# Layer 0 of a two-layer attention kernel: a pair's operand loads ordered before the loop's branch, and a loop of two batches a turn

## What was changed

SyncE's orders at the start of a pair (the second half of the keys, then the operands of the next pair) become a function, `begin_pair`. For the first pair of a batch it is called at the end of step 31 of the batch before, before the branch, with the same waits. The spreading of the gate goes, in all but the first batch, from step 7 to step 8, behind the operands of that pair. On GpSimd the total of step 11 goes behind that step's first sum of probabilities. On all five engines the loop of six turns with one batch becomes one of three turns with two; ScalarE's preload of the activation table stays once per turn. VectorE's and GpSimd's loops are changed like those shown.

```diff
@@ -384,17 +384,22 @@
                         load_first_operands(mb + 1 + (u + 1) // PAIRS, nxt, mb * 448 + 1344 if nxt == 0 else None)
                         load_second_queries(nxt)
 
+                def begin_pair(kind, mb, s):
+                    if not (kind == "first" and s == 0):
+                        wait(sp, t_ps, mb * 2 * S + 2 * S + 2 * s)
+                        load_second_keys(s // NT, 1)
+                    first_operands(kind, mb, s)
+
                 def step(kind, mb, s):
                     u, t = s // NT, s % NT
                     it = mb * PAIRS + PAIRS + u
                     nxt = (u + 1) % PAIRS
                     prev = evicted(kind, s)
                     late = kind == "first" and s <= NT
-                    if t == 0 and not (kind == "first" and s == 0):
-                        wait(sp, t_ps, mb * 2 * S + 2 * S + 2 * s)
-                        load_second_keys(u, 1)
-                    if t == 0 and not late:
-                        first_operands(kind, mb, s)
+                    if t == 0 and s and not late:
+                        begin_pair(kind, mb, s)
+                    if kind == "full" and s == 8:
+                        spread_gate(mb + 2)
                     if prev and prev[0] == "qk":
                         q = prev[1]
                         store_qk(mb, q)
@@ -428,7 +433,7 @@
                                 sp.wait_ge(fin_ok, mb * UNITS + g * CC + CC)
                                 store_y(mb, g)
                     if kind != "last":
-                        if s == 7:
+                        if s == 7 and kind == "first":
                             spread_gate(mb + 2)
                         if s == 4:
                             sp.wait_ge(v_ps, mb * NT + 2 * NT)
@@ -455,6 +460,9 @@
                                      wsplit[:].rearrange("p h n -> p (h n)").bitcast(F32)).then_inc(ws_out, 16)
                         if ahead(kind, u):
                             sp.dma_start(wr[:], w_raw[one(it + 1)].rearrange("o p n -> (o p) n")).then_inc(wr_in, 16)
+
+                    if s == S - 1 and kind != "last":
+                        begin_pair("full", mb + 1, 0)
 
                 for i in range(2):
                     sp.sem_inc(qd_out[i], 1)
@@ -498,9 +506,10 @@
                 load_maxima(0, 0)
                 for s in range(S):
                     step("first", -1, s)
-                with sp.Fori(0, B - 2) as mb:
-                    for s in range(S):
-                        step("full", mb, s)
+                with sp.Fori(0, (B - 2) // 2) as twice:
+                    for mb in (twice * 2, twice * 2 + 1):
+                        for s in range(S):
+                            step("full", mb, s)
                 for s in range(S):
                     step("last", B - 2, s)
                 spread_inverse(B * PAIRS - 1)
@@ -1026,10 +1036,11 @@
                 maxima_rows(0)
                 for s in range(S):
                     step("first", -1, s)
-                with act.Fori(0, B - 2) as mb:
+                with act.Fori(0, (B - 2) // 2) as twice:
                     act.preload_act_table_set("natural_log_exp_and_others")
-                    for s in range(S):
-                        step("full", mb, s)
+                    for mb in (twice * 2, twice * 2 + 1):
+                        for s in range(S):
+                            step("full", mb, s)
                 act.preload_act_table_set("natural_log_exp_and_others")
                 for s in range(S):
                     step("last", B - 2, s)
...
@@ -1348,7 +1360,7 @@
                     if t in (2, 4) and not (kind == "first" and s < NT):
                         refine(it - 1, t // 4)
                     if kind != "first":
-                        if s - 9 in range(UNITS) and (s - 9) % CC:
+                        if s - 9 in range(UNITS) and (s - 9) % CC and s != 11:
                             total(mb, s - 9)
                         for g, o, at in ((0, 1, 15), (0, 2, 16), (0, 3, 17), (1, 1, 21), (1, 2, 22), (1, 3, 23)):
                             if s == at:
@@ -1362,6 +1374,8 @@
                                 if s == NORMAL_AT[g][o]:
                                     normal(mb, g, o)
                     collect(kind, mb, s, 0)
+                    if kind != "first" and s == 11:
+                        total(mb, 2)
                     if t == NT - 1 and not (kind == "first" and s < NT):
                         divide(it - 1)
                     if s % NT == 3:
...
```

More of the change, by code:

```diff
@@ L768, in _ @@
                     step("first", -1, s)
-                with pe.Fori(0, B - 2) as mb:
-                    for s in range(S):
-                        step("full", mb, s)
+                with pe.Fori(0, (B - 2) // 2) as twice:
+                    for mb in (twice * 2, twice * 2 + 1):
+                        for s in range(S):
+                            step("full", mb, s)
                 for s in range(S):
@@ L1264, in _ @@
                     step("first", -1, s)
[L1265 to L1269, removed]
+                with dve.Fori(0, (B - 2) // 2) as twice:
+                    for mb in (twice * 2, twice * 2 + 1):
+                        ch[0] = 0
+                        for s in range(S):
+                            step("full", mb, s)
+                        assert ch[0] == STEPS, ch[0]
                 for s in range(S):
@@ L1373, in _ @@
                     step("first", -1, s)
-                with pool.Fori(0, B - 2) as mb:
-                    for s in range(S):
-                        step("full", mb, s)
+                with pool.Fori(0, (B - 2) // 2) as twice:
+                    for mb in (twice * 2, twice * 2 + 1):
+                        for s in range(S):
+                            step("full", mb, s)
                 for s in range(S):
```

## The computation

```python
# layer 0, per batch; N = 1024 pixels, 8 heads of 64
m = sigmoid(einsum('bchw,nc->bnhw', x, Wsp) + bsp)       # spatial gate, one map per head
mg = (adaptive_avg_pool2d(m, 7, 7) > 0.5)                # 7x7 cells, spread back to 32x32: mask
cw = sigmoid(relu(x.mean((2, 3)) @ Wse1.T + bse1) @ Wse2.T + bse2)
xf = (x * cw).reshape(B, C, N).transpose(0, 2, 1)
Q, K, V = heads(xf @ Wq.T + bq), heads(xf @ Wk.T + bk), heads(xf @ Wv.T + bv)
scores = Q @ K^T / 8 + (1 - mask_n * mask_m) * -1e9
attn = softmax(scores) @ V @ Wo.T + bo
x = layernorm(xf + attn)
# layer 1: attention with query width 32 per head, then W2 @ mish(W1 @ out + b1) + b2 + x
```

## Where the time went without the edit

| what | value |
|---|---|
| median of 3 runs | 3952.72 us (3947.85 to 3954.12) |
| profiled execution: time, span | 3946.14 us, 3944.0 us |
| mean granted TensorE clock | 0.973 |
| TensorE (PE) busy | 3674.5 us, 93% |
| VectorE (DVE) busy | 2094.4 us, 53% |
| ScalarE (ACT) busy | 1949.0 us, 49% |
| GpSimd (POOL) busy | 1925.9 us, 49% |
| DMA, mean of the span | 134 GB/s |

### Profiler output for the unedited kernel

How to read it: one execution, slowest core, us unless ns; L and a number is a source line. 1 busy time by engine, 2 the same in 40 slices (tenths; PEclk the granted TensorE clock), 3 DMA queues, 4 the chain that set the end, 5 groups by cost and what they waited for, 6 DMA issues and landing times. The chain is left out here.

```text
span 3944.0 us, 49352 instructions
## 1 busy us (share of the span) xinstructions
PE 3674.5 (93%) x14816; PEld 2140.7 (54%) x14816; DVE 2094.4 (53%) x2730; ACT 1949.0 (49%) x2831; POOL 1925.9 (49%) x1047
## 2 busy tenths in 40 slices
PE   4889999999999999999999757899999999999997
PEld 3546555556565465565565324455555555555554
DVE  4454452543534543534534213677777686868676
ACT  1234444454453444453453532665657575757564
POOL 0366687687686785786876960022213130303030
PEclk8999999999999999999999977999999999999998
DMA  6254535444464554355353214336454554646352
GB/s 209 85 151 140 168 104 153 148 128 144 130 177 120 138 161 139 120 160 157 104 152 118 56 41 125 96 99 179 116 169 127 152 151 133 187 109 202 96 157 78
DMA packets 249877, 530.40 MB, mean 134 GB/s; under 512 B 45008, under 2 KB 50768, under 8 KB 247536
## 3 DMA queue, kind: packets, MB, share of 16 engines
q1 hardware_dynamic: 249584, 526.81, 45.3%
HBM read 326.65 MB, written 115.34 MB: 112 GB/s over the span
## 5 line engine op out<-in xcount | busy, mean ns | idle before, releaser
L1292 POOL TENSOR_TENSOR zacc<-zacc,prob 128x1024 f32<-128x1024 f32 x448 | 1072.2, 2397 | 295.0 <-ACT prob L856 294.2
L856 ACT ACTIVATE prob<-ps_t 128x1024 f32<-128x1024 f32 x512 | 524.9, 1025 | 1043.0 <-PE ps_o L691 515.9
L1151 DVE TENSOR_REDUCE nmax<-ps_s 128x1 f32<-128x1024 f32 x512 | 626.0, 1223 | 776.9 <-PE ps_s L675 776.2
L1864 ACT ACTIVATE prob<-ps_s,nmax 128x1024 f32<-128x1024 f32 x512 | 569.6, 1113 | 504.8 <-DVE nmax L1993 502.1
L1993 DVE TENSOR_REDUCE nmax<-ps_s 128x1 f32<-128x1024 f32 x512 | 602.0, 1217 | 228.8 <-PE ps_s L1695 214.3
L1707 PE MATMUL ps_o<-prob,vs 128*64 128x512 f32 x2048 | 500.0, 609 | 5.0 <-DVE vs L2004 4.4
L691 PE MATMUL ps_o<-prob,vt 128*64 128x512 f32 x2048 | 500.5, 610 | 1.1 <-ACT prob L856 1.1
L656 PE MATMUL ps_t<-qa,ka 128*128 128x512 f32 x1024 | 458.2, 448 | 37.5 <-ACT prob L856 28.5
L675 PE MATMUL ps_s<-ka,qa 128*128 128x512 f32 x1024 | 359.0, 432 | 65.6 <-DMA ka<-mask_rows 43.3
L657 PE MATMUL ps_t<-qb,kb 70*128 70x512 f32 x1024 | 408.4, 399 | 0.0
L2174 POOL TENSOR_TENSOR al<-stage,ah 128x1024 fp32r<-128x1024 f32 x32 | 76.1, 2377 | 603.5 <-ACT ah L1912 603.5
(11 more groups left out here) (227 smaller groups left out, 5311.1 us busy)
## 6 DMA issues: line engine op xcount, KB each, us to landing
wm<-split_weights SPq DMA_DIRECT2D x114, 512.0 KB, 4.4
split_queries_keys<-sh SPq DMA_DIRECT2D x128, 256.0 KB, 2.0
split_queries_keys<-sl SPq DMA_DIRECT2D x128, 256.0 KB, 2.2
wqk<-split_qk_weights SPq DMA_DIRECT2D x60, 512.0 KB, 4.3
xraw<-in_x SPq DMA_DIRECT2D x8, 2048.0 KB, 7.9
qa<-split_queries_keys SPq DMA_DIRECT2D x32, 512.0 KB
ka<-split_queries_keys SPq DMA_DIRECT2D x32, 512.0 KB
qb<-split_queries_keys SPq DMA_DIRECT2D x32, 512.0 KB
```

Of the source, the lines that this page charges most:

```text
L856: act.activation(prob[SLOT[i]][:], ps_t[:], ACT.Exp).then_inc(exp_ok, 1)
L1151: dve.tensor_reduce(nmax[:, at:at + 1], ps_s[:], AX_X, ALU.max, negate=True).then_inc(max_ok, 1)
L1292: pool.tensor_tensor(zacc[j][:], zacc[j][:], prob[SLOT[2 * s + j]][:], ALU.add).then_inc(zacc_ok, 1)
L1864: act.activation(prob[SLOT[i + j]][:], ps_s[j][:], ACT.Exp, bias=nmax[:, n:n + 1], accum_out=zsum[:, n:n + 1]).then_inc(exp_ok, 1)
```

## Expected

TensorE was taken to bound layer 0; 27.7 us of operand waits and 24 us of slow matmuls made 52 us at most, of which 60%, 31 us, was counted, giving 3921 us, range 3897 to 3946.

## Timing with the edit

The kernel needs nearly the same time, 0.41% more.

The changed kernel takes 3966.39 us (median of 6 runs, 3963.91 to 3968.08), the kernel before 3950.35 us in the six runs beside and ahead of them. The ratio is 1.0041, with a 95% interval of 1.0029 to 1.0053: slower by 16 us, where 31 us less were forecast.

The account below looks back on a forecast made before the run.

Parts of the forecast that it names:

- the list of what the change adds: Layer 0's sum: 27.7 us of TensorE's waits and 24 us of slow matmuls, 52 us at most, 60% counted, 31 us.
- The way to slower that was named: Step 9: late gate stalls VectorE's cell sums and the searches; 58 us lost, 3980 us; slower by over 0.2%: chance 0.08.
- The gain at the operands: At turns' starts and step 8, operands come about 3 us earlier; of 52 us at most, 31 us gained.
- the 14 waits for operands: TensorE's searches in layer 0, two per batch, at the turn's start and step 8: 27.7 us, which should nearly vanish.
- The other term: Matmuls behind each of the 14 waits run at a lower clock, 1.7 us each, 24 us together.
- The branches: Layer 0's loop: three branches fewer on each engine add little.
- Nothing touches layer 1: Layer 1: the change was said not to touch it; no term was given for it.

## Review

### Why the prediction was wrong

The prediction said that the operands of a pair, issued some 3 us earlier at two places of each batch, would take most of TensorE's waits for them away, 31 us of at most 52. The time rose by 16 us. The step that failed is the list of what the change adds: GpSimd's total, moved behind a sum of probabilities in step 11, was in the diff and not in the sum at all. With that total put back alone the time was 3933.49 us, within the forecast range of 3897 to 3946 us, at half of the forecast gain.

**The main cause.** That one moved instruction costs 25 to 33 us. With it alone, the kernel before took 3974.25 us (ratio 1.0061); with it alone put back, the changed kernel took 3933.49 us (ratio 0.9958). Before, GpSimd stood waiting for its total just when VectorE scaled the mask's cells, in two instructions on at most 28 elements. With the total later, GpSimd does three sums of 2.3 us without a gap, and VectorE's second scaling takes 2.40 instead of 0.15 us. VectorE's maxima stand behind it in order, TensorE's search waits 3.9 instead of 1.7 us for them, and the matmuls behind that wait run slowly: in one turn eight of them took 3.68 instead of 1.94 us, and the granted clock was 0.50 from 766.97 us, where TensorE went on after its wait, to 772.00 us, the level of 1.2 GHz. Over the six turns of the loop the waits are 13.5 us longer than in the kernel before, and the matmuls behind them, up to the next scores, 14.1 us, together 27.6 us. Two stretches of six microseconds, each with the end of that wait and 3.5 us behind it, the kernel before (clock 1.00, all of it at 2.4 GHz) and then the changed one (0.65, a part of it at 1.2 GHz):

```profile
768.00:774.00 6.00, 4.30 (x18) 1.75 (x17) 5.18 (x8) 0.94 (x2) 3.58 (x2) 1.00 0.07 8
```

```profile
764.50:770.50 6.00, 3.53 (x8) 1.27 (x10) 4.66 (x8) 0.00 (x0) 1.26 (x1) 0.65 0.07 9
```

(from left: the stretch, its length, busy time of TensorE, its weight loads, VectorE, ScalarE, GpSimd, and then the granted clock.) That GpSimd's sums hold the scaling was shown by giving GpSimd a wait and leaving the order: with GpSimd idle behind its second sum, the scaling took 0.155 us again and the kernel 3939.02 us. The Trainium skill, "SBUF — State Buffer", section "Who interferes with whom", says that VectorE's scalar operations in a two-port mode and GpSimd's instructions hold one pair of ports exclusively, each for its whole instruction. The trace agrees in time, with the scalings' end at 763.72 us and the end of GpSimd's run at 763.70 us; which mode the scalings ran in it doesn't show.

**The way to slower that was named** had the right place and the wrong reason. It held that the gate, from which the mask is made, would land late behind the operands in the queue, that VectorE would stand still at its cell sums in step 9, and that the searches behind would wait. VectorE did hold up those searches, but the cell sums start right behind the maxima before them (751.48 us), with no wait for the gate. What held VectorE came one step later, at the scaling of the cells in step 10: GpSimd's sums, not a transfer.

**The gain at the operands** was real and mis-sized: with the total put back the time fell by 16 us, half of the forecast 31. The forecast placed the 14 waits for operands at the turns' starts and at step 8, and 13 of them are there; one, of 3.0 us in the last batch, stayed. But they fell from 27.7 to 16.1 us and didn't nearly vanish: from 14.1 to 6.0 us at the turns' starts, and from 10.7 to 7.0 us at step 8. The other term, slow matmuls behind each of the 14 waits at 1.7 us or 24 us, was taken from one wait and too large: in the kernel before nine of the waits have slow matmuls behind them, 0.9 to 1.7 us each and 12.6 us together, against the same matmuls at full clock (the ten at a turn's start take 2.6 us there, not the 2.3 us of the forecast).

At a turn's start without a branch the wait went from 2.73 to 1.64 us only: TensorE itself arrived 1.2 us earlier, and the operands, issued 3.5 us earlier, were there only 2.2 us earlier. Where the branch is taken, the wait moved to the probabilities. In the kernel with SyncE's orders alone and a loop of six turns, ScalarE's first instruction behind the branch came 4.5 to 5.0 us after its last one, where it was 3.2 to 3.7 us in the kernel before, and TensorE waited 2.4 to 2.8 us for probabilities there where it was 0.8 to 1.6. From 400 to 2200 us that makes 13.9 us less wait for operands and 8.3 us more for probabilities, and a time of 3937.47 us (ratio 0.9966). The Trainium skill, "Runtime: NRT & Kernel Launch", section "Instruction fetch mechanics", says that a taken branch out of the loaded window has to fetch its target by DMA first; a delay that is longer with operands under way fits that, but that the fetch itself waits was not isolated here.

**The branches** were rightly priced at little: three turns of two batches alone left the time where it was (ratio 0.9998, 0.9989 to 1.0008), whatever layer 0 may have gained and layer 1 lost by it.

**"Nothing touches layer 1"** failed in the time: it took 8.4 us longer. It goes with the loop of two batches, as all eight profiles show: 1464.7 to 1467.2 us in the four kernels with one batch per turn, 1469.6 to 1473.8 us in the four with two. The waits that grew are those of TensorE for the weights from memory, from 5.9 to 7.1 us in the four with one batch to 9.4 to 13.3 us in the four with two, most of the difference. Why is open. It isn't SyncE's orders, since the loops alone do it (1473.8 us); nor, by one execution, the place of layer 1's code, since with waits put ahead of it to move it to its place in the changed kernel it took 1464.7 us.

### What to carry to other kernels

An idle gap of an engine can be another engine's slot. Before an instruction is moved to close a gap on GpSimd, look at which VectorE instructions ran in it. Where one of them can be held, as the scaling was here, price it at one whole GpSimd instruction if what waits for VectorE is on the path, and at as much again if TensorE's clock falls in the longer wait: here 13.5 us of waits brought 14.1 us of slow matmuls. And go through every hunk of a diff: the smallest one, on an engine that is half idle, was worth more than the two that the change is named after. A wait that is shortened where a loop branches may come back at another engine: here more than half of the 13.9 us came back as waits for ScalarE, 8.3 us.

### What the runs showed of the hardware that was not expected

A VectorE scaling of 21 elements in 8 partitions takes 0.154 us alone and 2.398 us against GpSimd's stream of sums, one whole sum; two such scalings in a row waited for one sum each, so that GpSimd's next instruction went in between them. ScalarE's first instruction behind a loop's branch came 3.2 to 3.7 us after its last one, and 4.5 to 5.0 us after it when operands were being loaded at that time, at five branches each.
